# Power attention: another order of the work of a pair of heads on four engines

**Profiler page.** How to read it: one execution, slowest core, us unless ns; L and a number is a source line. 1 busy time by engine, 2 the same in 40 slices (tenths; PEclk the granted TensorE clock), 3 DMA queues, 4 the chain that set the end, 5 groups by cost and what they waited for, 6 DMA issues and landing times. The chain is left out here.

```text
span 1944.3 us, 30867 instructions
## 1 busy us (share of the span) xinstructions
PE 1445.7 (74%) x9624; PEld 1080.2 (56%) x9624; DVE 1270.2 (65%) x2549; ACT 1044.3 (54%) x2612; POOL 681.9 (35%) x689
## 2 busy tenths in 40 slices
PE   2499727954998134955799999999999999975790
PEld 1499703433998124943455555555555555544690
DVE  3665446647554564543688888888888888874551
ACT  2366524523766242643566666766666666653460
POOL 0187278100883743542022222222222222220526
PEclk9599958976999555975899999999999999995795
DMA  5022321001222223310000000000000000001123
GB/s 193 21 72 72 107 82 40 2 22 32 69 72 55 63 66 82 73 44 14 1 1 1 1 1 1 1 1 1 1 1 1 1 1 1 1 1 44 52 58 88
DMA packets 72460, 70.04 MB, mean 36 GB/s; under 512 B 12353, under 2 KB 63569, under 8 KB 72049
## 3 DMA queue, kind: packets, MB, share of 16 engines
q0 software_dynamic: 13312, 27.29, 6.2%
q1 hardware_dynamic: 58704, 31.35, 5.6%
q10 hardware_dynamic: 288, 9.47, 1.2%
HBM read 42.90 MB, written 25.17 MB: 35 GB/s over the span
## 5 line engine op out<-in xcount | busy, mean ns | idle before, releaser
L618 POOL DMA_INDIRECT m_xg<-xn_rows,m_row_of x224 | 252.3, 1126 | 414.2 <-POOLq L187 309.9
L661 ACT ACTIVATE m_hid<-m_h_ps,m_wb 128x128 f32<-128x128 f32 x896 | 255.6, 369 | 133.2 <-PE m_h_ps L687 132.5
L635 DVE COPY m_wb<-l_experts 128x1156 f32 x224 | 187.9, 840 | 168.9 <-DVE m_ys L647 153.9
L687 PE MATMUL m_h_ps<-m_xg_t,m_wb 128*128 128x128 f32 x1792 | 243.6, 280 | 1.3 <-ACT m_xg_t L655 0.6
L695 PE MATMUL m_y_ps<-m_wb,m_hid 128*128 128x128 f32 x1792 | 238.6, 276 | 1.4 <-ACT m_hid L661 1.4
L687 PEld LDWEIGHTS m_h_ps<-m_xg_t,m_wb 128*128 128x128 f32 x1792 | 223.9, 196 | 3.5 <-issue 2.6
L695 PEld LDWEIGHTS m_y_ps<-m_wb,m_hid 128*128 128x128 f32 x1792 | 219.6, 193 | 2.1 <-ACT m_hid L661 2.1
L1527 DVE SCALAR_TENSOR_TENSOR pa_a<-pa_s_ps,pa_decay 128x1024 f32<-128x1024 f32 (+1 forms) x192 | 194.0, 1038 | 8.2 <-PE pa_s_ps L1745 8.2
L1623 ACT ACTIVATE pa_a<-pa_a 128x1024 f32<-128x1024 f32 (+1 forms) x192 | 168.6, 909 | 45.3 <-DVE pa_a L1527 38.1
L1745 PE MATMUL pa_s_ps<-pa_q_t,pa_k_t 64*128 64x512 f32 (+3 forms) x1024 | 179.1, 467 | 1.9 <-ACT pa_k_t L1656 1.3
L1601 POOL TENSOR_TENSOR pa_y_rstd<-pa_sq_sum,pa_head_eps 128x8 f32<-128x8 f32 x64 | 13.4, 210 | 433.4 <-DVE pa_sq_sum L1567 433.4
(11 more groups left out here) (274 smaller groups left out, 2761.1 us busy)
## 6 DMA issues: line engine op xcount, KB each, us to landing
y_slots<-m_ys SPq DMA_DIRECT2D x224, 64.0 KB, 1.5
l_experts<-in_l_experts_dram ACTq DMA_DIRECT2D x2, 4624.0 KB, 14.6
xn_rows<-m_xn SPq DMA_DIRECT2D x24, 256.0 KB, 2.3
m_xg<-xn_rows,m_row_of POOLq DMA_INDIRECT x224, 3.2
m_yl<-y_slots,m_slot_of POOLq DMA_INDIRECT x128, 2.5
xn_rows<-m_cm_xn SPq DMA_DIRECT2D x8, 256.0 KB, 2.4
out_dram<-stream SPq DMA_DIRECT2D x8, 256.0 KB, 2.3
mb_yl<-y_slots,m_slot_of POOLq DMA_INDIRECT x64, 2.6
```

Of the source, the lines that this page charges most:

```text
L618: pool.indirect_dma_start(xg[j % R][:, :], None, net.xn_rows, bass.IndirectOffsetOnAxis(ap=row_of[:, j:j + 1], axis=0)).then_inc(gathered[ ...
L635: c["w_ready"].by(dve.tensor_copy(wb[j % W_RING][:, :], flat(experts.weights[:, bass.ds(e, 1), :])))
L661: last = act.activation(hid[j % 2][:, k, :], h_ps[j % 2][:, k, :], ACT.Gelu, bias=wb[j % W_RING][:, B1_AT + k:B1_AT + k + 1])
L687: last = pe.matmul(h_ps[j % 2][:, k, :], wb[j % W_RING][:, k * P:(k + 1) * P], xg_t[j % 2][:, :], start=True, stop=True, skip_group_check= ...
```

**Timings so far.**

- median of 3 runs: 1944.57 us (1944.45 to 1945.38)
- profiled execution: 1946.06 us, span 1944.3 us
- TensorE busy, whole span: 1445.7 us (74%)
- VectorE busy: 1270.2 us (65%)
- ScalarE busy: 1044.3 us (54%)
- GpSimd busy: 681.9 us (35%)
- in 1200 to 1300 us: TensorE, VectorE, ScalarE, GpSimd: 91.68, 85.64, 68.08, 22.39 us
- granted TensorE clock there: 1.00
- first and last `largest` start (last of its three operations): 948.5 and 1738.1 us

**Reference program.**

```python
q, k = rope(q), rope(k)
s = einsum('bthd,bshd->bhts', q, k) / d ** 0.5
logits = 2 * log(abs(s) + 1e-30) + log_G[:, :, :, None] - log_G[:, :, None, :]
logits = where(tril, logits, -inf)
a = exp(logits - max(logits, -1))          # = s^2 * decay, over its row maximum
y = (a @ v) / (sum(a, -1) + 1e-6)
y = (y - mean(y)) / sqrt(var(y) + 1e-9) * ln_w      # over the head's 64 channels
out = y.reshape(B, T, 1024) @ w_proj
```

**Patch.** On VectorE rope moves up behind the weighing, and the sum of squares of the step before moves behind the maxima. On GpSimd the normalisation loses its wait for the next maxima. On TensorE, y is turned one step later, and in front of the projection; the projection stands in front of the output group and the values; in a step without an output group the values are cut in two with the mask between; in a step with one, q and k are turned before the values; o is turned behind the next step's first scores. On ScalarE, the copies follow that order.

```diff
 SCORE_AT = {0: 0, 1: S, 3: S + 3 * P, 2: 2 * S}
 SCORE_W = 2 * S + 2 * P
 OUT_GROUP = 2
+VALUE_PARTS = ((0, "x"), (1, "y"), (3, "y"), (2, "z"))
 SCORE_PARTS = {"x": (0, S, (0,)), "y": (S, S, (1, 3)), "z": (2 * S, 2 * P, (2,))}
 
 
@@ -1578,13 +1579,13 @@
                 for h in range(heads):
                     weigh(h, "y")
                     weigh(h, "z")
+                    if h + 1 < heads:
+                        rope(h + 1)
                     if group_at(h) is not None:
                         add_group(group_at(h))
+                    largest(h)
                     if h >= 1:
                         sum_squares(h - 1)
-                    if h + 1 < heads:
-                        rope(h + 1)
-                    largest(h)
                     read_top(h)
                     if h + 1 < heads:
                         weigh(h + 1, "x")
@@ -1604,7 +1605,6 @@
 
                 def normalise(h):
                     c["rstd_ready"].wait(pool, h + 1)
-                    c["topped"].wait(pool, min(h + 2, heads))
                     both = y[h % 2][:, :, :, :].rearrange("p t u d -> p (t u) d")
                     c["y_ready"].by(pool.tensor_tensor(both, both, y_rstd[:, :].unsqueeze(2).broadcast_to([P, TB * RATIO, HD]),
                                                        ALU.mult))
@@ -1679,18 +1679,18 @@
                     square(h, "x")
                     if h >= 1:
                         square_y(h - 1)
+                    if h >= 2:
+                        keep_y(h - 2)
                     square(h, "y")
                     square(h, "z")
                     if h + 1 < heads:
                         decay_off(h + 1)
                         keep_v(h + 1)
-                    keep_o(h)
-                    if h + 1 < heads:
                         decay_diagonal(h + 1)
                         keep_qk(h + 1)
-                    if h >= 1:
-                        keep_y(h - 1)
+                    keep_o(h)
                 square_y(heads - 1)
+                keep_y(heads - 2)
                 keep_y(heads - 1)
 
             @block.tensor
@@ -1746,19 +1746,21 @@
                                              q_t[half, i * P:], start=True, stop=True, skip_group_check=True)
                     c[f"scored_{part}"].by(last)
 
-                def value(h):
-
-                    c["v_ready"].wait(pe, h + 1)
-                    c["y_raw"].wait(pe, h)
-                    c["added"].wait(pe, groups_before(h))
-                    for i, part in ((0, "x"), (1, "y"), (3, "y"), (2, "z")):
+                def value(h, parts):
+
+                    if parts[0][0] == 0:
+                        c["v_ready"].wait(pe, h + 1)
+                        c["y_raw"].wait(pe, h)
+                        c["added"].wait(pe, groups_before(h))
+                    for i, part in parts:
                         c[f"squared_{part}"].wait(pe, h + 1)
                         at = block_at(i, i)
                         for u in range(RATIO):
                             last = pe.matmul(o_ps[u * HD:(u + 1) * HD, i * P:], v[h % 2][:, i, :],
                                              a[:, u, at:at + (TB - i) * P], start=i == 0, stop=i == 2,
                                              skip_group_check=True)
-                    c["valued"].by(last)
+                    if parts[-1][0] == 2:
+                        c["valued"].by(last)
 
                 def turn_top(h):
                     c["topped"].wait(pe, h + 1)
@@ -1803,22 +1805,29 @@
                 for h in range(heads):
                     score(h, "y")
                     score(h, "z")
-                    if group_at(h) is not None:
-                        output_group(group_at(h), h)
+                    if h >= 2:
+                        turn_y(h - 2)
                     if h + 1 < heads:
                         project(h + 1)
                         spread(h + 1)
-                    value(h)
-                    if h + 1 < heads:
-                        mask(h + 1)
-                    turn_o(h)
-                    if h + 1 < heads:
-                        turn_qk(h + 1)
+                    if group_at(h) is not None:
+                        output_group(group_at(h), h)
+                        if h + 1 < heads:
+                            mask(h + 1)
+                            turn_qk(h + 1)
+                        value(h, VALUE_PARTS)
+                    else:
+                        value(h, VALUE_PARTS[:2])
+                        if h + 1 < heads:
+                            mask(h + 1)
+                        value(h, VALUE_PARTS[2:])
+                        if h + 1 < heads:
+                            turn_qk(h + 1)
                     turn_top(h)
                     if h + 1 < heads:
                         score(h + 1, "x")
-                    if h >= 1:
-                        turn_y(h - 1)
+                    turn_o(h)
+                turn_y(heads - 2)
                 turn_y(heads - 1)
                 output_group(heads - OUT_GROUP, heads)
```

**Predicted.** VectorE (85% busy) and TensorE (92%) had little to give; TensorE was to set pairs with output, the projection to decide those without. 32 x (-0.4 + 0.04) = -11 us gave 1934 us, range 1925 to 1945.

**Effect.** Faster: a run takes 0.83% less time than it did.

The kernel after the change took 1929.94 us (median of 4 runs, 1927.56 to 1931.49), beside 1944.97 us for the kernel before in 4 runs. The ratio is 0.9917, 95% interval 0.9900 to 0.9934: faster by 0.8%.

What follows compares the result with a forecast made beforehand.

Steps and rivals of the forecast that it cites:

- The step with output: Attention, pair of heads carrying the output group: rope starts at 4.5 instead of 6.2 us, 0.4 us saved of 13.46.
- Three waits of TensorE: Pair with output: waits for divided y (0.35 us), copied o (0.4) and maxima (about 0.3) go; a 0.55 rope wait comes.
- The step without output: Attention, pair without output group: turning y (0.59 us) before the projection takes what moving the sum of squares freed; estimated +0.04 us.
- Both together: Whole attention, 32 double pairs: 32 x (-0.4 + 0.04) = -11 us.
- The strongest way to slower: GpSimd's normalisation falls on VectorE's first weighing and division, 0.3 us a pair, giving 1953 us; slower at all: chance 0.13.

**Why the prediction was right, and where it was off.**

The forecast was 1934 us (1925 to 1945), faster with a chance of 0.70; measured 1929.94, ratio 0.9917.

**Main cause.** In a step with an output group (every second of the loop's 64 steps, each one sequence and key/value head), the next step's projection no longer stands behind the output matmuls, and o is turned behind the next step's first scores, so TensorE doesn't wait for its copy. VectorE's rope, which needs the projection, starts 4.42 instead of 6.18 us after the step's first weighing (scores times decay, on VectorE), and the step takes 12.95 instead of 13.46 us. Shown by itself: the kernel before with this order alone, the sum of squares, the turn of y and GpSimd's wait as before, took 1932.6 us (ratio 0.9935), and its attention (from the first to the last of the 64 steps, in the trace) 775.0 us, against 789.6 before and 772.6 after the whole change: 14.6 of 17.0 us. The forecast named this step, and TensorE's waits in it, as where the gain comes from. Which part of the order brings how much stays open: in the changed kernel, putting the output matmuls back ahead of the projection, the adding of the group ahead of rope and the values ahead of the turn of q and k lengthened the attention by 47.6 us, and turning o ahead of the maxima again by 36.0.

**The step with output: right, term mis-sized.** It was put at 0.40 us saved; measured 0.51. Three waits of TensorE were to go (for the divided y, the copied o and the maxima), 1.0 us together, and one of 0.55 us for the rope to come. The three did go; the new one was 0.78, as TensorE stood ready for it 6.6 us after the step's first weighing, and not at the 6.8 forecast. So these waits account for 0.21 us (0.99 - 0.78). Most of the rest is in times from one start on TensorE to the next, which the forecast left out: the output matmuls took 1.78 instead of 1.86 us, the gate's spread 0.22 instead of 0.31, and from the turn of the maxima to the first scores it was 1.02 instead of 1.11, as before the change those scores still waited for the copy of k, which ScalarE ended at 1213.77 us, and now don't. Rope's 1.76 us shrink to 0.51 because from rope's start to the turn of the maxima it is 6.26 us now, with TensorE's turn of q and k and its values in it, and was 4.99, VectorE's own work.

**The step without output: the sign of a small term missed.** The forecast said that turning y takes what the sum of squares frees, and put the balance at +0.04 us. It was -0.06: rope started 4.42 us after the weighing, not 4.52, since turning y cost 0.50 us from its start to the projection's, not the 0.59 read where it stood ahead of scores. The mechanism held: with the sum of squares put back in front of rope, and GpSimd's wait restored, the attention took 3.5 us more, 0.055 a step, though the sum itself takes 0.67. So a 0.67 us operation moved into a 1.2 us wait bought a twelfth of itself, because the engine it freed then waited 0.45 us for the projection.

**Both together.** Forecast 11 us less, measured 17.0 in the attention and 14.5 between the spans (the stages ahead came out 2.7 us later in that execution); by whole runs it is 15.0. The forecast was short by about 3 us in each of the two kinds of step: the size came out within its range because both errors were small, not because either term was exact.

**The strongest way to slower: the cost exists, but elsewhere.** The forecast feared that the normalisation on GpSimd, without its wait for the maxima, slows VectorE's first weighing and division. It did fall on the weighing (1223.56 to 1224.60 over 1223.23 to 1224.45), and the weighing's mean stayed at 1213 ns (1216 before); the division came after it. The weighing reads one operand from PSUM. Where it falls on operations with two SBUF operands the price is larger than feared: with the sum of squares put back in front of rope and no wait, the first of the three maxima over key blocks took 1474 ns in the mean instead of 951 and the kernel 1966.7 us (ratio 1.0098); the wait restored, 951 ns and 1933.0 us (0.9928). In the changed kernel, where the wait is gone, neither operation got longer (951 ns, and the normalisation 1043), since the sum that the normalisation needs comes behind the last maximum in VectorE's own list: what the removed wait ensured, the order ensures. What its removal alone is worth there was not run. The Trainium skill, "SBUF — State Buffer", section "SBUF: two separate sides", states that VectorE, with two SBUF inputs against a GpSimd operation that reads SBUF, takes the pair of ports that the two engines share as an exclusive lock, and that the later one is blocked until the instruction ends. The trace of the kernel with the sum in front and no wait agrees: GpSimd's multiplication, begun 0.31 us into VectorE's addition, took 1.55 us instead of 1.04, and VectorE's first maximum, issued beneath it, ended 0.82 us after the multiplication did, at 1.80 instead of 0.95 us.

**What to carry to other kernels.**

Before moving an operation into another engine's idle time, ask what the freed place waits for next: here the projection, so that 0.67 us bought 0.055. Put independent work (a projection, the next first scores) between a result and the matmuls that read its copy: without it TensorE stood 0.70 us for the copy of o here, and 0.80 for that of y. What such a move is worth depends on the order around it. A wait on a lightly loaded engine may be there to keep it off another engine's memory accesses; take it away only if the program's order still gives what it gave, and look at the mean durations of both engines' operations afterwards.

**What the runs showed of the hardware.**

GpSimd's 128x512 multiplication took 1.55 us instead of 1.04 when it began 0.31 us into VectorE's 128x768 addition of two SBUF operands, which kept its 0.96 us. VectorE's 128x768 maximum of two SBUF operands, issued beneath that multiplication, took 1.20 or 1.80 us instead of 0.95, by how much of the multiplication was left: both times it ended some 0.8 us after it. VectorE operations that read one operand from PSUM kept their length beneath the same multiplication: the weighing 1.21 us, adding the output group 0.68; beneath the weighing the multiplication, too, took its 1.04. With the sum of squares in front of rope, the wait that keeps the two apart took 31.3 us off an attention of 807.4, some 27 of them in the steps without output directly.

In that kernel without the wait, TensorE stood 1.81 us for the maxima and then, from about 1231.3 to 1234.6 us, showed a granted clock of 0.51, its lower level of 1.2 GHz for nearly all of it: the four matmuls of the first scores took 2.05 us instead of 1.13. Other steps had the same wait and stayed at 1.00, so the trace does not show what brings the fall.
